# A two-layer graph network: the table between the layers made in two halves of the node groups

## The edit

The four node groups are taken in two halves. x plus the bias is added up at the start of the kernel; each group's sum is then added to it. The norm, its root, the turning, the split, the products and the stores are each done by halves: of the first half as soon as its two groups are summed, of the second after the other two. A unit of products has one PSUM bank in place of two, three in turn. A high or low store takes four rows of one half in place of two rows of both: ten in place of nine on either queue. The order of VectorE's work is written out below. The sync queue's work ahead of the stores is as before.

```diff
+        AH, UN = A // 2, C // 2 + 1
+        QH = POS // 2
+
+        def made(h, u):
+
+            rows = 2 if u < UN - 1 else 1
+            return (ps[0:NP, unit_bank(h, u), 0:AH * rows * LO * C].rearrange("p (a q n) -> p q a n", a=AH, q=rows))
+
+        def unit_bank(h, u):
+            return 4 + (h * UN + u) % 3
+
+        def ytab_nodes(h, row, rows):
+            return (ytab[:, row:row + rows, h * QH:(h + 1) * QH, :].rearrange("p k n c -> p k (n c)")
+                    .rearrange("p k (a n) -> p k a n", a=AH)[:, :, :, C:])
+
+        def table_rows(h, row, rows):
+
+            return (bass.AP(ytab_d.tensor, row * NTP * C + h * QH * C, [[POS * C, NP], [NTP * C, rows], [1, QH * C]]),
+                    ytab[:, row:row + rows, h * QH:(h + 1) * QH, :].rearrange("p k n c -> p k (n c)"))
+
+
+        STORES = [(1, 0, 4), (3, 4, 4), (5, 8, 4), (7, 12, 4), (8, 2 * C, 1)]
...
                 load_edges(i, i, 0)
 
             sp.wait_ge(s_yz, 1)
-            for u in range(C // 2 + 1):
-                row, rows = (2 * u, 2) if u < C // 2 else (2 * C, 1)
-                sp.wait_ge(s_yh, u + 1)
-                sp.dma_start(bass.AP(ytab_d.tensor, row * NTP * C, [[POS * C, NP], [NTP * C, rows], [1, POS * C]]),
-                             ytab[:, row:row + rows, :, :].rearrange("p k n c -> p k (n c)")).then_inc(s_ytabh, 16)
+            for h in range(2):
+                for u, row, rows in STORES:
+                    sp.wait_ge(s_yh, h * UN + u + 1)
+                    to, what = table_rows(h, row, rows)
+                    sp.dma_start(to, what).then_inc(s_ytabh, 16)
             sp.wait_ge(s_ones, U * 16)
             sp.wait_ge(s_pats, 32)
-            sp.wait_ge(s_ytabh, (C // 2 + 1) * 16)
-            sp.wait_ge(s_ytabl, (C // 2 + 1) * 16)
+            sp.wait_ge(s_ytabh, 2 * len(STORES) * 16)
+            sp.wait_ge(s_ytabl, 2 * len(STORES) * 16)
...
-            for u in range(C // 2 + 1):
-                row, rows = (C + 2 * u, 2) if u < C // 2 else (2 * C + 1, 1)
-                pool.wait_ge(s_yl, u + 1)
-                nc.gpsimd.dma_start(bass.AP(ytab_d.tensor, row * NTP * C, [[POS * C, NP], [NTP * C, rows], [1, POS * C]]),
-                                    ytab[:, row:row + rows, :, :].rearrange("p k n c -> p k (n c)")).then_inc(s_ytabl, 16)
+            for h in range(2):
+                for u, row, rows in STORES:
+                    pool.wait_ge(s_yl, h * UN + u + 1)
+                    to, what = table_rows(h, row + (C if u < UN - 1 else 1), rows)
+                    nc.gpsimd.dma_start(to, what).then_inc(s_ytabl, 16)
...
+            def roots(h):
+                at = h * (S // 2)
+                act.wait_ge(s_var, h + 1)
+                nc.scalar.sqrt(st[:, 2, at:at + S // 2], st[:, 1, at:at + S // 2]).then_inc(s_std, 1)
+
+            roots(0)
+            for h in range(2):
+                act.wait_ge(s_xt, (h + 1) * AH)
+                nc.scalar.activation(xt[:, 0, h * AH:(h + 1) * AH, :],
+                                     ps[:, 7, h * 256:h * 256 + AH * NP].rearrange("p (a n) -> p a n", a=AH), ACT.Copy,
+                                     scale=X1S).then_inc(s_xth, 1)
+                for u in range(UN):
+                    if (h, u) == (0, 3):
+                        roots(1)
+                    act.wait_ge(s_yp, h * UN + u + 1)
+                    if u < UN - 1:
+                        nc.scalar.activation(ytab_nodes(h, 2 * u, 2), made(h, u), ACT.Copy, scale=YS).then_inc(s_yh, 1)
+                    else:
+                        nc.scalar.activation(ytab_nodes(h, 2 * C, 1), made(h, u), ACT.Copy, scale=bsc[0:NP, 0:1]
+                                             ).then_inc(s_yh, 1)
...
+            dve.wait_ge(s_wts, 48)
+            nc.vector.tensor_tensor(y[:], xn[:], b0[:].unsqueeze(1).broadcast_to([NP, S, C]), ALU.add)
...
+            def centre(first, n):
+
+                a, b = first, first + n
+                link(nc.vector.tensor_reduce(st[:, 0, a:b], y[:, a:b, :], AX.X, ALU.add))
+                link(nc.vector.tensor_scalar(st[:, 0, a:b], st[:, 0, a:b], 1.0 / C, None, ALU.mult))
+                link(nc.vector.tensor_tensor(yd[:, a:b, :], y[:, a:b, :], st[:, 0, a:b].unsqueeze(2).broadcast_to([NP, n, C]),
+                                             ALU.subtract))
+                link(nc.vector.tensor_tensor(yq[:, a:b, :], yd[:, a:b, :], yd[:, a:b, :], ALU.mult))
+                link(nc.vector.tensor_reduce(st[:, 1, a:b], yq[:, a:b, :], AX.X, ALU.add))
+                nc.vector.tensor_scalar(st[:, 1, a:b], st[:, 1, a:b], 1.0 / C, 1e-5, ALU.mult, ALU.add).then_inc(s_var, 1)
+
+            def divide(res, first, n, which):
+                a, b = first, first + n
                 dve.wait_ge(s_std, which)
-                link(nc.vector.reciprocal(st[:, 3, :], st[:, 2, :]))
-                return nc.vector.tensor_tensor(res[:], yd[:], st[:, 3, :].unsqueeze(2).broadcast_to([NP, S, C]), ALU.mult)
+                link(nc.vector.reciprocal(st[:, 3, a:b], st[:, 2, a:b]))
...
+            def product(a):
                 dve.wait_ge(s_q, a + 1)
                 bank = NODE_BANK[a % 2]
                 nc.vector.tensor_tensor(
                     tq, ps[0:NP, bank:bank + 4, :].rearrange("p b n -> p (b n)").rearrange("p (l o u) -> p l o u", l=LO, u=C),
                     xn[:, a * LO:(a + 1) * LO, :].unsqueeze(2).broadcast_to([NP, LO, C, C]), ALU.mult).then_inc(s_qd, 1)
                 dve.wait_ge(s_qd, a + 1)
+
+            def summed(a):
                 link(nc.vector.tensor_reduce(yq[:, a * LO:(a + 1) * LO, :], tq, AX.X, ALU.add))
-            link(nc.vector.tensor_tensor(y[:], xn[:], yq[:], ALU.add))
-            link(nc.vector.tensor_tensor(y[:], y[:], b0[:].unsqueeze(1).broadcast_to([NP, S, C]), ALU.add))
-            layer_norm(xn, 1).then_inc(s_x1, 1)
+                link(nc.vector.tensor_tensor(y[:, a * LO:(a + 1) * LO, :], y[:, a * LO:(a + 1) * LO, :],
+                                             yq[:, a * LO:(a + 1) * LO, :], ALU.add))
+
+            def low_nodes(h):
+                dve.wait_ge(s_xth, h + 1)
+                nc.vector.scalar_tensor_tensor(xt[:, 1, h * AH:(h + 1) * AH, :],
+                                               ps[:, 7, h * 256:h * 256 + AH * NP].rearrange("p (a n) -> p a n", a=AH), X1S,
+                                               xt[:, 0, h * AH:(h + 1) * AH, :], ALU.mult, ALU.subtract).then_inc(s_xtl, 1)
+
+            def low_rows(h, us):
+                for u in us:
+                    dve.wait_ge(s_yh, h * UN + u + 1)
+                    if u < UN - 1:
+                        for q in range(2):
+                            ins = nc.vector.scalar_tensor_tensor(
+                                ytab_nodes(h, C + 2 * u + q, 1)[:, 0], made(h, u)[:, q], YS,
+                                ytab_nodes(h, 2 * u + q, 1)[:, 0], ALU.mult, ALU.subtract)
+                        ins.then_inc(s_yl, 1)
+                    else:
+                        nc.vector.scalar_tensor_tensor(ytab_nodes(h, 2 * C + 1, 1), made(h, u), bsc[0:NP, 0:1],
+                                                       ytab_nodes(h, 2 * C, 1), ALU.mult, ALU.subtract).then_inc(s_yl, 1)
+
+
+            SH = S // 2
+            for a in range(2):
+                product(a)
+                summed(a)
+            centre(0, SH)
+            product(2)
+            divide(xn, 0, SH, 1).then_inc(s_x1, 1)
+            summed(2)
+            low_nodes(0)
+            product(3)
+            summed(3)
+            centre(SH, SH)
+            low_rows(0, range(2))
+            divide(xn, SH, SH, 2).then_inc(s_x1, 1)
+            low_rows(0, range(2, UN))
+            low_nodes(1)
+            low_rows(1, range(UN))
             split_low(0)
...
+            for h in range(2):
+                pe.wait_ge(s_x1, h + 1)
+                for a in range(h * AH, (h + 1) * AH):
+                    at = h * 256 + (a - h * AH) * NP
+                    nc.tensor.transpose(ps[:, 7, at:at + NP], xn[:, a * LO:(a + 1) * LO, :].rearrange("p l c -> p (l c)"),
+                                        ident[0:NP, 0:NP]).then_inc(s_xt, 1)
+                pe.wait_ge(s_xth, h + 1)
+                pe.wait_ge(s_xtl, h + 1)
+                pe.wait_ge(s_kb, 1)
+                for u in range(UN):
+                    if h * UN + u >= 3:
+                        pe.wait_ge(s_yl, h * UN + u - 2)
+                    n = 256 if u < UN - 1 else 128
+                    into = ps[0:NP, unit_bank(h, u), :]
+                    for a in range(AH):
+                        for at, (sx, sk) in enumerate(((0, 0), (1, 0), (0, 1))):
+                            ins = nc.tensor.matmul(into[:, a * n:(a + 1) * n], xt[:, sx, h * AH + a, :],
+                                                   kb[:, sk, 2 * u:2 * u + n // 128, :, :].rearrange("p q l i -> p (q l i)"),
+                                                   start=(at == 0), stop=(at == 2))
```

(26 more changed lines are left out.)

## The computation

```python
# layer 0: messages of two nodes through a 16x16x16 tensor, summed by row
messages = jnp.einsum('eu,ev,uvw->ew', x[row], x[col], W_tp)
out = jnp.zeros((x.shape[0], D)).at[row].add(messages)
x = _layernorm(x + out @ weight.T + bias)
# layer 1: a 16x16 matrix made of each edge's features, applied to the neighbour, summed by node
bond_mats = (bond_features @ kernel + bias).reshape(E, d, d)
msgs = jnp.einsum('eij,ej->ei', bond_mats, atom_features[pair_indices[:, 1]])
aggregated = jax.ops.segment_sum(msgs, pair_indices[:, 0], num_segments=N)
x = _layernorm(x + aggregated)
```

## Baseline

| | |
|---|---|
| median of three runs | 870.74 us |
| the profiled execution | 868.6 us, span 866.9 us |
| PE busy | 729.8 us (84%) |
| PE weight loads | 433.4 us (50%) |
| VectorE busy | 733.1 us (85%) |
| ScalarE busy | 680.4 us (78%) |
| GpSimd busy | 30.3 us (3%) |

### One profiled run, no edit

One profiled execution on the slowest core, in us unless ns is written; L12 is line 12 of the kernel. 1 busy time (PEld: TensorE's weight loads), 2 busy tenths in 40 slices (PEclk: granted clock), 3 DMA queues, 4 the chain that ended last, 5 costly groups with the idle time before them and its releaser, 6 DMA issues.

```text
span 866.9 us, 21216 instructions
## 1 busy us (share of the span) xinstructions
PE 729.8 (84%) x5172; PEld 433.4 (50%) x5173; DVE 733.1 (85%) x1672; ACT 680.4 (78%) x1141; POOL 30.3 (3%) x55
## 2 busy tenths in 40 slices
PE   4699999999999999933397899888898888998885
PEld 4465555555555555523254555455454544554552
DVE  6999999999999999875497877778696977887895
ACT  4499999999999999614487877778786877877782
POOL 2400000000000000103000000000000000000001
PEclk9999999999999999967599999899998999998999
DMA  4666766676677667416546555465646555454744
GB/s 124 202 208 233 247 229 230 235 242 233 223 242 241 227 225 242 128 30 179 140 114 179 148 156 146 130 163 146 171 128 178 154 153 154 136 161 128 185 122 143
DMA packets 97835, 152.88 MB, mean 176 GB/s; under 512 B 21016, under 2 KB 86749, under 8 KB 97810
## 3 DMA queue, kind: packets, MB, share of 16 engines
q1 hardware_dynamic: 95730, 146.92, 55.9%
q0 software_dynamic: 1840, 5.63, 2.2%
q10 hardware_dynamic: 240, 0.04, 0.0%
HBM read 93.33 MB, written 48.64 MB: 164 GB/s over the span
## 4 chain that ended last, share of the span: by engine, by line
PE 31%; DMA 9%; SPq 9%; issue 5%; DVE 5%; ACT 3%; ACTq 0%; DVEq 0%
PE ps L1318 24%; DMA hoh<-one_hots_kept 8%; PE ps L1307 5%; SPq L500 3%; SPq L511 2%; ACT habs L738 2%; PE ps L1380 1%; DVE vst L1147 1%; DVE yq L1151 1%; SPq L524 1%; SPq L522 1%; DMA message_parts<-reg 1%; SPq L518 1%; SPq L539 1%; SPq L532 0%
## 5 line engine op out<-in xcount | busy, mean ns | idle before, releaser
L1318 PE MATMUL ps<-hoh,vst 125*128 125x392 f16 x3300 | 597.1, 337 | 69.8 <-DMA hoh<-one_hots_kept 51.4
L1318 PEld LDWEIGHTS ps<-hoh,vst 125*128 125x128 f16 x3300 | 314.9, 100 | 322.1 <-DMA hoh<-one_hots_kept 60.3
L738 ACT ACTIVATE habs<-iota_hi,nodes 125x392 f32<-125x392 f16 x594 | 344.7, 637 | 3.0 <-DVE nodes L1036 2.3
L748 ACT ACTIVATE hoh<-habs 125x784 f16<-125x784 f32 (+1 forms) x330 | 264.3, 802 | 23.5 <-PE ps L1318 23.5
L1048 DVE TENSOR_SCALAR hoh<-iota_hi,nodes 125x392 f16<-125x392 f16 x726 | 195.6, 315 | 0.0
L1054 DVE TENSOR_TENSOR vst<-gparts,nodes 125x1280 f16<-125x1280 f16 x165 | 134.9, 818 | 0.0
L1054 DVE TENSOR_TENSOR vst<-mpart,nodes 125x1280 f16<-125x1280 f16 x165 | 134.9, 817 | 0.0
L1182 DVE TENSOR_TENSOR reg<-ps,reg 125x960 f32<-125x960 f32 x66 | 65.3, 989 | 76.3 <-ACT reg L761 74.7
L1307 PE MATMUL ps<-ywin,est 59*128 x825 | 75.9, 223 | 27.9 <-issue 27.8
L761 ACT COPY reg<-ps 125x960 f32<-125x960 f32 x66 | 53.7, 813 | 45.6 <-PE ps L1307 45.3
L1307 PEld LDWEIGHTS ps<-ywin,est 59*128 59x128 f16 x825 | 57.7, 94 | 57.6 <-issue 49.9
(11 more groups left out here) (181 smaller groups left out, 275.8 us busy)
## 6 DMA issues: line engine op xcount, KB each, us to landing
one_hots_kept<-hoh SPq DMA_DIRECT2D x165, 196.0 KB, 3.9
hoh<-one_hots_kept SPq DMA_DIRECT2D x165, 196.0 KB, 5.2
reg<-dst_scratch SPq DMA_DIRECT2D x35, 781.2 KB, 4.1
est<-eparts SPq DMA_DIRECT2D x105, 97.7 KB, 3.3
nodes<-nodes_kept SPq DMA_DIRECT2D x35, 212.5 KB, 3.4
raw<-in_edge_dram SPq DMA_DIRECT2D x36, 195.3 KB, 4.0
nodes_kept<-nodes SPq DMA_DIRECT2D x33, 212.5 KB, 4.3
efr<-in_edge_dram SPq DMA_DIRECT2D x35, 195.3 KB
```

Source lines behind the costliest of these rows:

```text
L738: ins = nc.scalar.activation(habs[:, c, a, :], iota_hi[:], ACT.Abs, bias=hi8[:, i, t:t + 1], scale=-1.0)
L748: nc.scalar.activation(hoh[:, k, first:first + m, :], habs[:, c, 0:m, :], ACT.Relu, bias=1.0, scale=-1.0).then_inc(z.hoh_act, 1)
L1318: ins = nc.tensor.matmul(acc, vst[:, k, a, g, :], hoh[:, k, a, :], start=False, stop=False, skip_group_check=True)
```

## Expected

One chain through VectorE, the table's stores and the sync queue was taken as the bound: 400.5 plus 2.2, 4.9, 5.0 and 5.3 to 8.2 gives 418 to 421, some 10 us lost; forecast 880.5 us, between 875 and 888.

## On the chip

The edit cost 1.0% of the run time.

The change made the kernel slower. Its median over 20 runs is 876.44 us (871.97 to 884.82), that of the kernel before, run beside it, 867.34 us (862.72 to 875.20, 20 runs): 1.0105 of the time before, 95% interval 1.0076 to 1.0135, or about 9.1 us. Ratios go by fast runs alone, those at most 1.5% above the fastest of the same kernel, and medians by all runs.

A forecast was written before the change was run, and what follows sets the result against it.

The forecast's parts named there:

- That layer two moves with the table's landing: Between the layers: whatever lands later at the sync queue moves all of layer two, as TensorE has no work until its loads come.
- The sum for the stage: Stage between the layers: last low row, split, edge loads, ten stores and last landing give 418 to 421, where it was 407.8.
- VectorE's last low row: End of VectorE's work on the table: expected at about 400.5, where it ended at 399.9, the same work in smaller pieces.
- The split of 2.2 us: VectorE's split of the edge features' low part, now behind the second half's last low row: adds 2.2 us before any high store.
- the six loads of 4.9 us: Sync queue's six edge loads, which wait for the split and stand ahead of the high stores: add 4.9 us.
- Ten stores: Sync queue's stores of the table's high rows, behind the edge loads: 5.0 us at the median issue of 0.50 us.
- The last landing: End of the table's stores: 5.3 to 8.2 us until the last one lands.
- The 416 us: Table's landing if smaller pieces that contend with no low rows shorten the stage: 416 in place of 418 to 421.
- The added sum of x and the bias at the start: Start of the kernel: falls into VectorE's wait for the identity matrix and costs about nothing.
- The way to the other side: Sync queue not held by the split: first half's stores from about 377, last landing near 404, 4 us earlier, 867 us; faster 0.05.

## Afterwards

### Why the prediction was right

The forecast was 10 us slower, 880.5 us from a base of 870.7, because the split of the edge features' low part, one instruction of 2.2 us on VectorE, had moved behind the last row of the table; measured were 9.1 us, 1.0105 of the time before (1.0076 to 1.0135), 876.44 us from a base that more runs put at 867.3.

The main cause is the one forecast, and it needs none of the halves. In the kernel before, in whole rows, that one line moved behind the last low row gave 1.0103 (1.0069 to 1.0137), the same loss. The sync queue issues in program order; its six loads of edge parts wait for the split, and they stand ahead of the table's high stores. So the queue stood 34.9 us on that wait (17.1 before), and the first high store, whose rows were ready by 377.9, went at 404.6. With the stores moved ahead of the edge loads in program order and the split left late, stores did start at 377.15, and TensorE's first matmul that adds up messages of layer two (the reference's layer 1), the first scatter, came at 427.2 us (428.9 in a second trace), where it came at 438.3 with the change and at 431.2 before.

With the line put back behind the norm, the halved kernel's first scatter came at 430.6 us, and at 432.4 in a second trace, where two traces of the kernel before have 431.2 and 430.3: the stage won back all or nearly all of its loss. The time followed only in part: 871.14 us against 866.44, 1.0062 (1.0027 to 1.0098), and 1.0045 (0.9999 to 1.0091) when run again. What kept some 4 us there is open.

That layer two moves with the table's landing held as forecast: the sync queue went on behind the landing at 407.95 us before and at 414.75 after, and the first scatter came 23.2 and 23.5 us later. So the stage cost 7.1 us in these traces. The other 2 of the 9.1 us stand in no row of the stage; the interval of the ratio, 6.6 to 11.7 us, reaches down to 7.1, so they may be no more than the spread of the runs.

The sum for the stage fared less well than the time, which came out so near in part by luck: the sum was too long, and the runs lost 2 us more than the stage shows. It added up to 418 to 421 us for the table's landing, 10 to 13 us later than before, or 416 if the stores met no others; the table had landed at 414.7, 6.8 us later.

- VectorE's last low row was put at 400.5, with little saved; it came at 398.3, 1.6 us sooner than before.
- The split of 2.2 us was 2.17, and the six loads of 4.9 us took 4.0.
- Ten stores were put at 5.0 us by the median issue of 0.50; issued in a row they took 7.3. The DMA engines were busy for 0.97 of that stretch, 404.63 to 411.91 us, which points to the transfers rather than the issue; no run tried that apart.
- The last landing was the most mis-sized term: it was put at 5.3 us (the median of GpSimd's stores) to 8.2 us (the last high store), both from a stretch where two queues stored at once, and with GpSimd's low stores already gone it took 3.2. The 416 us allowed for stores that contend less, but not enough.

The added sum of x and the bias at the start fell into VectorE's wait for the identity matrix, as forecast: it ran at 9.66 to 10.35 us, in a wait that was 1.35 us long before and 0.19 us after, and the stage between the layers began no later for it (its first node products at 352.5 us, 353.2 before).

The way to the other side was to be 4 us gained if the queue were not held. The stage did that when the stores stood first: first scatter 4.0 us sooner than before, 1.4 in the second pair of traces. The time did not follow: 1.0024 (0.9992 to 1.0055) and again 1.0002 (0.9962 to 1.0043), where 4 us would be about 0.995. The length of layer two, 430.6 and 435.7 us in two traces of the unchanged kernel, varies by more than such a gain, and whether the halves take it back there stays open.

A sentence of the Trainium skill bears on the held queue, page "DMA: Bandwidth & Descriptors", section "Anatomy of one DMA — SWDGE (gpsimd) path": a semaphore wait is served by the issuing sequencer before a transfer is dispatched, and the DMA engines just consume their queues. The trace agrees, for the sync engine's queue too: DMA engines were busy for 0.36 of the time from 390 to 398 us (0.82 before), while the high rows lay ready behind a wait.

### What to carry to other kernels

When work on a compute engine is reordered, list what waits for each moved instruction, and then what stands behind those waits on the same issuing queue: a store that depends on nothing moved can still be held. Restructuring that lets rows be ready early can pay only if the queue that ships them reaches them; move the queue's order along with the engine's. Here that undid the loss (1.0024 and 1.0002 with the stores ahead of the edge loads), but no gain over the kernel before was shown. For a term of a sum, take the landing time of a transfer from a stretch in which as many queues are busy as will be then.

### What the runs showed of the hardware

The landing time of a store of the table depended on which queues were storing. The busy time by stretch (stretch, its length, busy us of PE, PEld, VectorE, ScalarE and GpSimd, then TensorE's granted clock, the DMA engines' busy share and GB/s), for the kernel before:

```profile
390.00:398.00 8.00, 7.54 (x75) 7.09 (x73) 7.77 (x13) 6.25 (x8) 4.53 (x6) 1.00 0.82 244
398.00:403.00 5.00, 0.34 (x1) 0.10 (x1) 3.35 (x11) 2.90 (x5) 2.04 (x3) 0.88 0.90 231
```

and after:

```profile
390.00:398.00 8.00, 6.18 (x54) 5.32 (x54) 5.90 (x19) 5.21 (x10) 3.54 (x5) 1.00 0.36 102
398.00:403.00 5.00, 0.34 (x1) 0.10 (x1) 3.55 (x10) 2.32 (x4) 1.32 (x2) 0.81 0.48 135
```

At a share of 0.82 to 0.90, with stores of two queues in flight, GpSimd's stores landed in 5.3 us and the last high store in 8.2; at 0.36 to 0.48, with no stores but GpSimd's in flight, in 3.0 us. The last high store, when the sync queue stored alone later, took 3.2 us, though the share had been 0.97 while the stores ahead of it were issued, so the share alone does not tell the landing time. With the split early and the halves kept, both queues stored at once again: the share was 0.93 from 390 to 398 us, and the last landing took 8.0 us once more. In a second trace of that kernel the high stores were issued more slowly (a median of 1.40 us each, the last at 403.3) and the last landed in 4.7 us, with the table there at 408.0 in place of 407.2. The size of the last store does not explain the difference: the 55.1 KB store took 3.2 us with the sync queue alone and 8.0 or 4.7 with both, and the kernel before with its split moved late, whose sync queue also stored alone, landed a last store of 110.2 KB in 3.6. The Trainium skill, page "DMA: Bandwidth & Descriptors", section "Issuing engines are not separate DMA queues", says that transfers from all issuing engines run on the same 16 DMA engines and interleave; these numbers agree. The short landing is one part of why a kernel whose high stores began 16 us late lost only 7; the other is that it issued them back to back, in 7.3 us in place of 13.3.

The spread in the length of layer two was not expected either: 430.6 and 435.7 us in two executions of the same kernel, 431.5 and 437.6 in another, with its first scatter, and so the stage ahead of it, reproducible to within 2 us.
